# Attention scores of two head groups from 32-row slices, in bursts of four over five PSUM banks

### Which function is being tuned?

```python
x = x + 0.5 * ffn(layernorm(x), ...)       # routed feed-forward attention, first
x = x + attn(layernorm(x), ...)            # the change is here
x = x + 0.5 * ffn(layernorm(x), ...)       # routed feed-forward attention, second

def attn(x, W_qkv, b_qkv, W_out, b_out):   # 4 x 512 x 128, 16 heads of 8
    q, k, v = ...                          # x @ W_qkv.T + b_qkv, by heads
    scores = einsum('bqhd,bkhd->bhqk', q, k) / sqrt(8)
    out = einsum('bhqk,bkhd->bqhd', softmax(scores), v)
    return out.reshape(b, s, d) @ W_out.T + b_out
```

### What was edited?

For head groups 2 and 3 (steps 32 to 63) the four score products of one query tile are issued together at every fourth step. Each multiplies the 32 rows of its head directly (`qk[r, g, 0]` with `qk[r, g, 1]`), not a padded copy of 128 rows. The four results go to four of the five banks 0, 1, 2, 4 and 6; all four banks are taken ahead of the first product. The turned scores of those steps have two banks (3 and 7) where they had three, and the helper transposes of those steps take a bank of the five. The padded copies of the queries of groups 2 and 3 are no longer made. Groups 0 and 1 are as they were.

```diff
+BURSTS_FROM = 2
...
             for g in range(1, NG):
-                for c in range(2):
+                for c in range(0 if g < BURSTS_FROM else 1, 2):
                     set_alone(g, c)
...
             SCORES, EXPONENTS, GATHERED, HELPERS = (0, 1, 2), (3, 4, 7), (5,), (6,)
+            BURST_SCORES, FEW_EXPONENTS = (0, 1, 2, 4, 6), (3, 7)
+            BURST_STEP = BURSTS_FROM * GU
...
+            def burst(s):
+                g, k = s // GU, s // GH % QT
+                if k == 0:
+                    pe.wait_ge(qk_split, 2 * g + 2)
+                o = [take("attention", s + j, BURST_SCORES) for j in range(GH)]
+                for j in range(GH):
+                    r = slice(R * j, R * (j + 1))
+                    mm(o[j][:], qk[r, g, 0, k * P:(k + 1) * P], qk[r, g, 1, :], start=True, stop=True).then_inc(ms_mm, 1)
+
+            def helpers(s):
+                return HELPERS if s < BURST_STEP else BURST_SCORES
+
             def maxima(g):
-                o = take("maxima", g, HELPERS)
+                o = take("maxima", g, helpers(GU * g + MAXIMA_STEP))
...
-                o = take("turned", i, EXPONENTS if i < STEPS - LAG else EXPONENTS + SCORES)
+                o = take("turned", i, EXPONENTS if i < BURST_STEP - LAG else FEW_EXPONENTS if i < STEPS - LAG else EXPONENTS + SCORES)
...
             def turn_out(g):
-                o = take("out", g, HELPERS)
+                o = take("out", g, helpers(GU * g + TURN_STEP))
...
             for s in range(END):
-                if s < STEPS:
+                if s < BURST_STEP:
                     attention(s)
+                elif s < STEPS and s % GH == 0:
+                    burst(s)
                 if 0 <= s - LAG < STEPS:
                     turned(s - LAG)
```

### What did one profiled run look like?

The page is one execution under the profiler, slowest core; times in us unless marked ns, Lnnn a source line. Parts: engine busy times, 40 slices in busy tenths (PEclk is TensorE's granted clock), DMA queues, the critical chain, the costliest instruction groups (busy, mean ns, idle before and its releaser), DMA issues.

```text
span 397.2 us, 8348 instructions; the slowest of 8 cores (395.5 to 397.2 us)
## 1 busy us (share of the span) xinstructions
PE 363.9 (92%) x1740; PEld 270.5 (68%) x1740; DVE 291.9 (73%) x835; ACT 294.7 (74%) x854; POOL 236.5 (60%) x413
## 2 busy tenths in 40 slices
PE   6978899999999989988888999987979999999992
PEld 5756668787877767766664555346768778888871
DVE  3879977878787867778589878116897877778764
ACT  4559889988989878776675666855268888888872
POOL 1085589989999899874643000000056787877774
PEclk9989999999999999999999999998889999999998
DMA  5865508291928077735332021000033077445330
GB/s 135 221 182 159 148 14 247 71 273 48 258 60 262 6 227 225 188 137 182 107 70 55 9 49 26 2 0 1 2 106 96 14 211 210 133 134 163 108 106 14
DMA packets 26625, 46.27 MB, mean 116 GB/s; under 512 B 1617, under 2 KB 21586, under 8 KB 22482
## 3 DMA queue, kind: packets, MB, share of 16 engines
q1 hardware_dynamic: 26434, 45.75, 40.1%
q10 hardware_dynamic: 144, 0.00, 0.0%
HBM read 26.81 MB, written 16.91 MB: 110 GB/s over the span
## 4 chain that ended last, share of the span: by engine, by line
PE 51%; POOL 17%; issue 10%; DVE 9%; ACT 9%; DMA 1%; DVEq 0%; POOLq 0%; ACTq 0%; SPq 0%
PE bank L469 10%; PE bank L471 9%; PE bank L470 9%; PE bank L701 4%; PE bank L713 4%; PE bank L686 3%; POOL ot L1531 3%; PE bank L537 3%; POOL wo L1503 3%; POOL vt L1509 3%; PE bank L547 2%; POOL ot L1532 2%; PE bank L549 2%; PE bank L548 2%; ACT vt L908 2%
## 5 line engine op out<-in xcount | busy, mean ns | idle before, releaser
L1292 DVE SCALAR_TENSOR_TENSOR vt<-bank,gate,vt 128x128 f32<-128x128 f32 x256 | 71.8, 343 | 31.0 <-ACT vt L908 30.8
L908 ACT ACTIVATE vt<-bank,gate 128x128 f32<-128x128 f32 x256 | 73.4, 381 | 16.4 <-DVE gate L1191 9.1
L1509 POOL TENSOR_TENSOR vt<-vt 128x256 f32<-128x256 f32 x64 | 47.8, 747 | 59.7 <-DVE vt L1292 59.5
L942 ACT ACTIVATE ot<-bank,gn 128x128 f32<-128x128 f32 x192 | 55.2, 378 | 14.5 <-PE bank L471 11.6
L1306 DVE SCALAR_TENSOR_TENSOR ot<-bank,gn,ot 128x128 f32<-128x128 f32 x184 | 51.3, 341 | 8.0 <-ACT ot L942 7.9
L469 PE MATMUL bank<-wv,xhl 128*128 128x512 f32 x124 | 51.7, 417 | 2.1 <-POOL wv L1497 1.5
L470 PE MATMUL bank<-wv,xhl 128*128 128x512 f32 x124 | 49.9, 403 | 0.0
L471 PE MATMUL bank<-wv,xhl 128*128 128x512 f32 x124 | 49.9, 403 | 0.0
L1023 ACT ACTIVATE pm<-bank 128x512 f32<-128x512 f32 x64 | 34.4, 603 | 16.5 <-PE bank L701 16.2
L1374 DVE TENSOR_REDUCE mmax<-bank 128x1 f32<-128x512 f32 x64 | 40.0, 684 | 6.8 <-PE bank L686 6.5
L1335 DVE TENSOR_TENSOR pt<-bank,pt 128x512 fp32r<-128x512 f32 x48 | 32.9, 685 | 15.7 <-ACT pt L930 15.7
(11 more groups left out here) (186 smaller groups left out, 833.4 us busy)
## 6 DMA issues: line engine op xcount, KB each, us to landing
wv_split<-wv SPq DMA_DIRECT2D x8, 1024.0 KB, 6.1
wo_split<-wo SPq DMA_DIRECT2D x8, 1024.0 KB, 10.2
wv<-wv_split SPq DMA_DIRECT2D x8, 1024.0 KB, 9.0
wo<-wo_split SPq DMA_DIRECT2D x8, 1024.0 KB, 6.2
rawv<-in_L_ffn_v_w SPq DMA_DIRECT2D x8, 512.0 KB, 6.5
rawo<-in_L_ffn_o_w SPq DMA_DIRECT2D x8, 512.0 KB, 10.6
alone<-qk SPq DMA_DIRECT2D x28, 64.0 KB, 2.0
qraw<-in_L_ffn_q_w SPq DMA_DIRECT2D x1, 512.0 KB, 7.9
```

Source lines behind the costliest of these rows:

```text
L908: last = activation(vt[:, w % 2, e * P:(e + 1) * P], o[:, e * P:(e + 1) * P], ACT.Copy, scale=gate[:, f, k, h * E + e:h * E + e + 1])
L942: last = activation(ot[:, u % 3, e * D:(e + 1) * D], o[:, e * D:(e + 1) * D], ACT.Copy, scale=gn[:, j % 2, k, e:e + 1])
L1292: last = v.scalar_tensor_tensor(o, p[:, e * P:(e + 1) * P], gate[:, f, k, h * E + G + e:h * E + G + e + 1], o, ALU.mult, ALU.add)
L1509: own.link(g_.tensor_tensor(a[:, 0:2 * P], a[:, 0:2 * P], a[:, 2 * P:4 * P], ALU.add))
```

### How long did it take before?

| what | us |
| --- | --- |
| median of 3 runs | 399.24 (398.55 to 401.62) |
| the profiled execution's own time | 399.22 |
| its span on the slowest core | 397.2 (cores: 395.5 to 397.2) |
| TensorE busy in the span | 363.9 (92%) |
| VectorE, ScalarE, GpSimd busy | 291.9 (73%), 294.7 (74%), 236.5 (60%) |
| mean granted TensorE clock by core | 0.979 to 0.990 |
| attention scores (L686) | first 200.8, last 248.0, 64 products |
| turned scores (L701) | first 215.6, last 261.3, 64 products |

### Did it help?

The edit cost 1.2% of the run time.

| | before | after |
| --- | --- | --- |
| median | 399.05 us (4 runs) | 404.24 us (402.95 to 404.78, 4 runs) |
| ratio to before | | 1.0119, 95% interval 1.009 to 1.0147 |
| profiled span on the slowest core | 397.2 us | 402.8 us |
| TensorE busy in it | 363.9 us | 363.5 us |
| attention stage (first score product to the start of the last gathering product), range over 8 cores | 62.9 to 63.1 us | 67.4 us on each |

The kernel became slower by 1.2%, which is 4.75 us of 399.05; the two medians lie 5.2 us apart. The stage of the change grew by about 4.4 us on every core.

A forecast was written before the change was run, and what follows sets the result against it. TensorE was taken to bound the attention stage. A gain of 0.9 us in eight cycles and about 0.5 us in those with helper transposes gave 399.2 - 1.4 = 397.8 us, range 395.0 to 401.5.

The forecast's parts named there:

- What bounds the stage: Middle layer's attention, steps 32 to 63: TensorE bounds each 3.08 us cycle; its work falls to about 2.3, below VectorE's 2.58.
- The four slices run together: Burst of four score products: small products overlap, so four row slices take an estimated 0.35 us instead of 0.94.
- The rival that the prediction priced: Four slices run one after another (0.94 us), loop 3.56, eight cycles add 3.8: 403.1 us; slower by over 1%: 0.08.
- The loop of the two banks: Turned products on two banks: 2.97 us until a bank is free again, 0.11 under 3.08, 0.9 us in eight cycles.
- The cycles with helper transposes gain about 0.5 us more: Steps 32 to 63, cycles with helper transposes: VectorE has slack there, so they gain about 0.5 us more.
- A burst that waits for VectorE: A burst needing the bank of a helper's neighbour empties VectorE for a moment; counted inside the about 0.5 us gain.
- The rest only moves forward: The tail of exponentials behind step 63 and the second feed-forward layer only move forward, with no further gain counted.
- the shorter list of padded copies: Padded query copies, fewer after the change: they were not waited for before, so no gain was counted.

### Why was the prediction wrong?

The main cause: the five PSUM banks for the bursts (four score products issued together) left two banks to the turned scores, the products whose exponentials ScalarE takes, where they had three. With that bank split alone and padded products one by one as before, the attention stage took 67.2 us where the kernel before has 63.0 and the changed kernel 67.4; with the bursts kept and the third bank given back, it took 64.6 us, and the whole kernel 1.0012 times the time before (0.9987 to 1.0037) in place of 1.0119. With two banks, padded products in bursts took 69.5 us. So in the stage the bank split cost 4.2 us, the bursts 2.3, and the 32-row slices gave back 2.1.

- **What bounds the stage** (TensorE, without idle time in the 3.08 us of a cycle of four score products, four turned products and one gathering): right for the kernel before. That the bursts bring TensorE's work in a cycle down to 2.3 us, under the 2.58 of VectorE, was not borne out: with the third bank given back, a cycle in which TensorE had no idle time still took 2.80 us. The sum of back-to-back paces left out the gaps between different products; taking the saving of 0.59 off 3.08 would have given 2.5. In windows of seven cycles, first after, then before:

```profile
225.99:253.07 27.08, 23.43 (x126) 8.78 (x125) 19.68 (x34) 16.85 (x30) 0.58 (x3) 1.00 0.09 20
```

```profile
223.30:246.58 23.28, 23.13 (x126) 12.29 (x126) 19.67 (x34) 15.32 (x30) 0.71 (x4) 1.00 0.15 35
```

  The columns are length, busy time of TensorE's products, its weight loads, VectorE, ScalarE and GpSimd, the granted clock, the DMA share and GB/s. The clock is 1.00 in both, so it has no part in the longer stage. The seven cycles are 3.80 us longer; the first cycle with a burst adds 0.81 (3.88 in place of 3.07), and the tail behind the bursts is 0.2 shorter. TensorE's busy share falls from 99% to 87%, but its busy time does not fall. That column does not measure its work: a product's record lasts 0.39 us and more where products follow each other every 0.24, so products that stand apart count as busy for longer than products in a row.
- **The four slices run together** (estimated at 0.35 us): right in kind, 0.44 us measured, against 0.93 for four padded ones in the same place. The rival that the prediction priced, slices one after another, didn't happen; that its 403.1 us lies near the measured 404.24 is luck, as the slowdown came by another road. The Trainium skill, page "TensorE: Matmul & The Clock Gate", section "Measured speedup vs the span model", gives a speedup of 3.07 for four row tiles of 32 rows and 512 columns. Here it is 0.93/0.44 = 2.1, for a burst between full-size products, and the measured number decides for this kernel.
- **The loop of the two banks**: this is the step that failed. With two banks a turned product waits until ScalarE has read the one two places before it. So a cycle holds a chain: first turned product, its exponential, third turned product, gathering, fourth turned product, burst, and the first turned product of the next cycle. The prediction named this loop and had it close at 2.97 us, 0.11 under the old cycle; it closes at 3.66 us. The mechanism was right, and four terms were too short: third turned product to gathering 0.24 forecast and 0.40 measured, fourth turned product 0.24 and 0.43, burst 0.35 and 0.44, first turned product until its exponential starts 0.40 and 0.65. Together that is 0.69 us a cycle, or 5.5 us in eight, and turns a gain of 0.9 into a loss. The 0.24 was the pace of products of one shape back to back, and the 0.40 the length of a product's record. The trace of before already had the longer terms. ScalarE, waiting, began 0.55 us after the start of the product that it waited for (241.61 to 242.16), and a turned product that had waited stood 0.40 us ahead of its gathering:

```profile
236.39 0.47 PE L701 MATMUL bank<-qk,alone 128*128 128x512 f32 x1
236.79 1.06 PE L713 MATMUL bank<-pm,vext 128*32 128x512 f32 x8
```

  In the loop the products stand between other shapes and behind waits, and there their weights are loaded later. The weight loads show it (start, duration, engine, line; idle time before), first in the changed kernel, then with padded bursts:

```profile
234.74 0.19 PEld L716 LDWEIGHTS bank<-qk,alone 128*128 128x128 f32 x1 [0.84 <-issue]
235.17 0.19 PEld L698 LDWEIGHTS bank<-qk 32*128 32x128 f32 x4 [0.25 <-issue]
235.61 0.19 PEld L716 LDWEIGHTS bank<-qk,alone 128*128 128x128 f32 x1 [0.25 <-issue]
```

```profile
229.95 0.19 PEld L716 LDWEIGHTS bank<-qk,alone 128*128 128x128 f32 x1 [0.84 <-issue]
230.06 0.89 PEld L698 LDWEIGHTS bank<-qk,alone 128*128 128x128 f32 x4
```

  Ahead of and behind the slices the load starts 0.43 and 0.44 us after the load before it; with one shape it starts 0.11 us after (230.06 against 229.95), while the product before still runs. This adds to the loop's length and is not a cause by itself: with the third bank given back, the same changes of shape went with plain cycles of 2.79 to 3.19 us, where the kernel before has 3.07 to 3.22.
- **The cycles with helper transposes gain about 0.5 us more**: this missed too. The two with the transposes of the maxima went from 3.49 to 4.10 and 4.11 us, and the one with those of the output from 3.71 to 4.04; in the changed kernel these transposes stand ahead of the burst, inside the loop. A burst that waits for VectorE, which the prediction counted inside that term, showed only where the loop was opened: 0.35 to 0.71 us with three banks for the turned scores, and up to 1.04 us with the gathering a step earlier.
- **The rest only moves forward**: the tail behind the last burst kept its pace, and the shorter list of padded copies brought nothing that can be seen.

The Trainium skill, page "TensorEngine Tiling (Array Packing)", section "Gotcha 1: PSUM Pressure", says that row tiling increases the pressure on PSUM, and that different row tiles write to different banks. This kernel is written that way, four slices into four banks at once, and the turned scores' third bank paid for it, at 4.2 us of the stage; that slices could not share a bank, no run here shows.

What stays open: the remaining 1.6 us of the stage with three banks for the turned scores were read from cycle lengths and waits for VectorE, and not tried apart; and the 0.7 us outside the stage.

### What carries over to other kernels?

Before a change that makes one product faster at the price of a PSUM bank, walk the loop of the ring that loses the bank: issue, result, reader, release, and everything that stands in TensorE's program between two issues to the same bank. Take its terms from rows where the product stands behind a wait or a change of shape. The back-to-back pace (0.24 us here) is only the lower bound, and four terms taken too short made 3.66 us look like 2.97. An engine that is busy for 99% of a stage before a change can stand idle after it, and the kernel be slower, when it then waits for an engine that waits for it.

### What did the runs show of the hardware?

- Four 32-row products of 512 columns, into four banks, took 0.44 us from the first's start to the start of the next full-size product (231.51 to 231.95 in the changed kernel), against 0.93 us for four padded ones in the same place (230.29 to 231.22 in the run with padded bursts).
- A weight load ran ahead of a running product when both had 128 rows (0.11 us behind the load before, in the run with padded bursts). Between 128 rows and a 32-row slice, in either direction, the load started 0.43 and 0.44 us behind the load before (234.74, 235.17 and 235.61 in the changed kernel).
